# A transformer layer on one core: the attention's division in two items, staging ahead of two splits, and three tables of slots laid out anew

## The chip, the cores and the metric

One Trainium2 chip, one of its cores. The metric is the device time of one execution in microseconds (us). Three executions of the kernel before took 888.25, 890.67 and 891.51 us; the median is 890.67.

## The reference

Four sequences of 1024 tokens, 256 features, float32. A token's row is looked up, normalised and sent through an attention of 16 heads of width 16, whose scores are scaled and shifted by norms of the whole sequence's q, k and x; then a second normalisation and a feed-forward of two linear layers whose weights are ternary and whose inputs are rounded to 8 bits, with a GELU between them.

```python
h = take(projection, x)                                   # (4, 1024, 256)
q, k, v = split_heads(layernorm(h) @ W_qkv + b_qkv)
sim = -(q_row_2 - 2.0 * q @ k.T + k_col_2) / (fro_q * inf_xt)   # (4, 16, 1024, 1024)
h = h + (softmax(sim) @ v) @ W_proj + b_proj
h = h + bitlinear(gelu(bitlinear(layernorm(h), W1, b1)), W2, b2)
# bitlinear: ternary weights at their mean absolute value, rows at 127 / their largest value
```

## The kernel before

The work is a pipeline of rounds. Round b (b = 0 to 3) computes the attention of sequence b; beside it, round b prepares sequence b+1 (normalisation, q, k, v, the norms, and the staging of its first heads) and runs projection and feed-forward of sequence b-1. A round before (b = -1) prepares sequence 0 and a tail (b = 4) does the feed-forward of sequence 3.

**Slots.** A round has 64 slots: 4 groups of 4 heads (GROUP = 16 slots each), two halves of the queries in each, 8 key tiles in a half. In a slot s TensorE (PE) makes the scores of the slot, two pairs of heads in two products each (s_ps, L551), then multiplies the exponentials of slot s-1 with the values (o_ps, `values`, L501); ScalarE (ACT) takes the two exponentials of the slot (probs, L606, two instructions). PE's scores wait until ACT has read the same scores' buffer two pairs earlier. VectorE (DVE) takes a half's result out of PSUM (`take_o`, L1179) in the slots with s % 8 == 1.

**Items.** All other work is cut into items that tables hang onto slots: `FIRST` for round 0, `FULL` for round 1, `FULL_2` (the same without three items) for round 2, `LAST` for round 3. Every engine walks through the same table in order and executes its own part of each item, after its part of the slot. Nothing but semaphores ties an engine to the slot that another is in: an item's slot fixes its place in each engine's queue. Items with a product on PE use two PSUM banks (m_ps) in turn, as numbered units; PE may begin unit n when DVE has emptied unit n-2 (`unit_free`). Names: `xT` transposes the normalised rows; `qa`/`q`, `ka`/`k`, `va`/`v` are halves of the q, k, v products (one name alone does both halves); `sq`, `sk`, `absq`, `xsum`, `diag`, `qrow`, `stat` compute norms; `fold` makes scales of them; `split` writes q or k as a high and a low part to DRAM (parts_dram, 1 MB each; heads 0 to 7 are ("k", 0) and ("q", 0)); `stage` reads them back as the operands qh and kh of a group (16 DMAs, 2 MB); `gather` and `load` look rows up (POOL); `proj` is the projection; `xq`, `xqT`, `up`, `gelu`, `gq`, `gT`, `down` are the feed-forward of one tile of 128 tokens; `store` writes a sequence out; `wload`, `wabs`, `wsum`, `tern`, `wT` prepare the weights in round 0.

**The division.** Each o_ps holds the unnormalised output and the sums of the exponentials. For each group SP runs `divide` (L657) in slot 1 of the next group: it waits until both halves are out of PSUM, fetches the sums (16 KB, L661), copies the rows into attn (L666), waits for DVE's reciprocals (`invert`, L1113, in slot 2), sends them to DRAM (L670), waits for that and reads them back spread over the rows (a_div, L675). POOL multiplies (`normalise`, L813) once for two groups, in slots 35 and 3 of the next round. `proj` needs both products.

**What orders the work.** All of SP's DMAs go through one queue in program order: splits, stages, the division's DMAs, stores. In a slot SP does `divide`, then `stage(b, g + 1)`, then the table's items. The staging of the next round's first group is an item, ("stage", 0): in `FULL` it stands in slot 49 behind ("split", ("k", 1)), in `FIRST` in slot 48, one slot before `divide`. Its SP part waits at its start for both splits ahead of it to have landed.

Of the kernel before, what the change touches and what calls it, by code (L numbers as in the profile page):

```python
# [12 lines left out]
B, N, D = 4, 1024, 256  # L13
# [8 lines left out]
NG = H // GH  # L22
# [20 lines left out]
def table(*rows):  # L43
# [12 lines left out]


FULL = {
    0: [("xT", 0)], 1: [("xT", 1)], 3: [("xT", 2)], 4: [("xT", 3)], 5: [("qa", 0), ("q", 0)],
    6: [("ka", 0), ("k", 0)], 7: [("proj", 0)], 8: [("proj", 1)], 9: [("proj", 2)],  # L60
    10: [("proj", 3), ("proj", 4)], 11: [("proj", 5), ("proj", 6)], 12: [("proj", 7)],
# [3 lines left out]
    24: [("gelu", range(0, 4)), ("k", 1), ("qa", 3), ("q", 3)], 25: [("gq", 0), ("k", 2), ("k", 3)],  # L65
    29: [("sk", 1), ("sq", 0)], 30: [("sk", 0), ("gq", 1), ("sq", 1)], 31: [("xqT", 4), ("diag", 0)],
    32: [("gT", 0)], 33: [("gq", 2), ("down", 0)], 34: [("gT", 1)], 35: [("down", 1), ("gq", 3)],
    36: [("stat", 0)], 37: [("absq", 0), ("xsum", 0), ("v", 0)],
    38: [("xqT", 5), ("xq", 6), ("qrow", 0), ("xq", 7)], 39: [("qrow", 1)], 40: [("gT", 2)], 41: [("up", 4)],
    42: [("up", 5)], 43: [("gT", 3), ("base", 0)], 44: [("diag", 1), ("down", 2), ("xqT", 6)], 45: [("up", 6)],  # L70
    46: [("xqT", 7), ("stat", 1), ("down", 3), ("up", 7), ("gelu", range(4, 8))],
# [4 lines left out]
    63: [("down", 6), ("down", 7), ("store", 0)],  # L76
}


# [1 line left out]


FIRST = {
# [5 lines left out]
    25: [("norm", 1)], 28: [("base", 0), ("wabs", 0)], 29: [("sk", 0)], 30: [("sk", 1)], 32: [("diag", 0)],  # L89
    33: [("stat", 0)], 34: [("wsum", 0)], 35: [("diag", 1)], 39: [("wsum", 1)],  # L90
    40: [("stat", 1), ("fold", 0), ("split", ("k", 0))], 41: [("va", 0)], 42: [("v", 0)], 43: [("tern", 0)],
# [6 lines left out]
LAST = {
    9: [("proj", 0)], 10: [("proj", 1)], 11: [("proj", 2)], 12: [("proj", 3)], 13: [("proj", 4)],
    14: [("proj", 5)], 15: [("proj", 6)], 16: [("proj", 7)],  # L100
    22: [("rstd", 0), ("load", 0), ("xq", 0), ("xq", 1)], 23: [("xqT", 0), ("xqT", 1)],
    24: [("xq", 2), ("up", 0)], 25: [("up", 1), ("xq", 3)], 26: [("xqT", 2)], 27: [("xq", 4)], 28: [("xqT", 3)],
    29: [("up", 2), ("up", 3), ("xqT", 4), ("gelu", range(0, 4))],
    30: [("gq", 0), ("up", 4), ("gq", 1), ("gT", 0)], 31: [("xq", 5)], 32: [("gT", 1)],
    33: [("down", 0), ("gq", 2)], 34: [("xqT", 5)], 36: [("xq", 6)], 38: [("gq", 3)], 40: [("up", 5)],
    41: [("xqT", 6)], 45: [("xq", 7)], 46: [("base", 0)], 49: [("xqT", 7)],
    50: [("gT", 2), ("up", 6), ("up", 7), ("down", 1), ("gT", 3), ("gelu", range(4, 8))],
    51: [("down", 2), ("down", 3)], 53: [("gq", 4), ("gq", 5)], 54: [("gT", 4), ("gq", 6)], 55: [("gT", 5)],
    56: [("down", 4), ("gq", 7)], 57: [("gT", 6)], 58: [("down", 5)], 59: [("gT", 7)], 60: [("down", 6)],
    61: [("down", 7)], 62: [("store", 0)],  # L110
}

PRE_ITEMS = table(("stats", 0, 0), ("norm", 0, 0), *[("xT", u, 0) for u in range(4)], ("gather", 0, 0),
# [73 lines left out]
def block_kernel(nc, x, table, w_qkv, b_qkv, w_proj, b_proj, w1, b1, w2, b2, out):  # L187
# [3 lines left out]
    with ctx:  # L191
# [34 lines left out]
        xT = sb("xT", [P, DT, N])  # L226
# [389 lines left out]
        def _(sp):  # L616
# [37 lines left out]
                    sp.dma_start(q_buf[r + 48:r + 64, :, :], q_of[:, 1, :, :].rearrange("h d n -> d h n"))\  # L654
                      .then_inc(sem_in, 16)

            def divide(b, g):  # L657

                n = b * NG + g
                sp.wait_ge(o_read, HALVES * (n + 1))  # L660
                sp.dma_start(sums[:], o_sb[HD:P:32, :]).then_inc(sums_in, 16)  # L661
                if g == 0 and b > 0:
                    sp.wait_ge(unit_full, units_of_rounds(b) + ROUNDS[b][1][("proj", NT - 1)] + 1)
                for hh in range(GH):
                    r = (g % 2) * GH * HD + hh * HD
# [61 lines left out]
        def _(pool):  # L727
# [109 lines left out]
        def _(dve):  # L837
# [315 lines left out]
            def slot(b, s, carried):  # L1153
                g = s // GROUP
                if s == 0:
                    dve.wait_ge(fold_ready, b + 1)
                    pass_wait(dve, passed_dve)
                    dve_wide["now"] = dve.value_load(wide[0:1, 0:1], min_val=0, max_val=1)
                    row_maxima(b, 0)
                if s % NT == 1:  # L1160
                    if s > 1:
                        take_o(b, s // NT - 1)
                    elif b > 0:
                        take_o(b - 1, OGS - 1)
# [42 lines left out]
```

## Time and profile before

| | before |
|---|---|
| median of 3 executions | 890.67 us |
| the profiled execution | 887.26 us |
| its span, first to last instruction | 885.5 us |
| PE busy | 713.6 us (81%) |
| ACT busy | 556.6 us (63%) |
| DVE busy | 491.4 us (55%) |
| POOL busy | 161.9 us (18%) |
| mean granted TensorE clock | 0.925 of 2.4 GHz |

A busy PE in a profile is not a PE at its peak: matmuls are pipelined and their ends are modelled. An ACT row of "x2" is the two exponentials of one slot, and the number in brackets is what ACT idled before them, so the two numbers added are the duration of a slot, from the end of one slot's exponentials to the next's.

### The profile page before, as it was taken

The numbers are of one execution on the slowest core, as the hardware profiler recorded it, in microseconds if no ns is written. First come the engines' busy times: TensorE is split into PE (matmuls) and PEld (weight loads), VectorE is DVE, ScalarE is ACT, GpSimd is POOL, SyncE is SP. The second block draws the span as 40 slices with busy tenths as digits, with TensorE's granted clock in tenths as the row PEclk, the third lists the DMA queues.
The fourth block names the chain that finished last, engine by engine and source line by source line (L and its number), as shares of the span: only waits on it lengthen the run. The fifth ranks groups of instructions, "written<-read, shape, count | busy, mean of one in ns | idle before, by whom it ended". The sixth has DMA issues, their size and how long they took to land.

```text
span 885.5 us, 11820 instructions
## 1 busy us (share of the span) xinstructions
PE 713.6 (81%) x4293; PEld 267.3 (30%) x4308; DVE 491.4 (55%) x1123; ACT 556.6 (63%) x570; POOL 161.9 (18%) x156
## 2 busy tenths in 40 slices
PE   0770499999499999998879999998699989974554
PEld 0330132223133423343324233333233232423232
DVE  5584214837212568766814677686014682734995
ACT  0000377888377679888656788796488899960231
POOL 4410134120001230350110500400013212001100
PEclk9995699999699999999989999999799999997575
DMA  4104972655726153623764261515861624110001
GB/s 137 47 2 132 228 164 77 92 96 126 118 96 104 29 112 43 106 62 111 138 169 66 71 97 43 78 40 154 180 111 46 122 53 71 24 61 13 1 1 48
DMA packets 31875, 76.78 MB, mean 87 GB/s; under 512 B 12609, under 2 KB 14273, under 8 KB 31297
## 3 DMA queue, kind: packets, MB, share of 16 engines
q1 hardware_dynamic: 27648, 66.50, 37.5%
q0 software_dynamic: 3072, 8.39, 3.4%
q10 hardware_dynamic: 1088, 1.05, 0.4%
q8 instruction: 37, 0.61, 0.3%
q14 instruction: 30, 0.24, 0.1%
HBM read 49.69 MB, written 21.76 MB: 81 GB/s over the span
## 4 chain that ended last, share of the span: by engine, by line
PE 52%; DVE 13%; ACT 11%; DMA 8%; SPq 5%; issue 3%; POOL 0%; DVEq 0%; POOLq 0%
PE o_ps L501 19%; PE s_ps L551 15%; ACT probs L606 10%; PE m_ps L426 5%; DMA qh<-parts_dram 4%; PE m_ps L457 3%; DMA sums<-o_sb 3%; PE m_ps L487 2%; PE m_ps L472 2%; DVE hid L1094 2%; DVE sg L1050 2%; PE m_ps L435 1%; DMA parts_dram<-work 1%; DVE hid L1054 1%; PE m_ps L480 1%
## 5 line engine op out<-in xcount | busy, mean ns | idle before, releaser
L606 ACT ACTIVATE probs<-s_ps 128x1024 f32<-128x1024 f32 x512 | 491.7, 1023 | 204.0 <-PE s_ps L551 202.4
L501 PE MATMUL o_ps<-probs,vs 128*32 128x512 f32 x2048 | 275.7, 611 | 0.3 <-ACT probs L606 0.3
L551 PE MATMUL s_ps<-qh,kh 64*128 64x512 f32 x1024 | 214.8, 473 | 64.5 <-DMA qh<-parts_dram 52.3
L551 PEld LDWEIGHTS s_ps<-qh,kh 64*128 64x128 f32 x1024 | 87.0, 186 | 230.4 <-ACT probs L606 150.9
L426 PE MATMUL m_ps<-xT,wqkv 128*128 128x512 f32 x128 | 65.5, 634 | 1.3 <-DVE xT L929 0.8
L809 POOL COPY vs<-vn 128x512 f32<-128x512 f32 x16 | 10.1, 628 | 304.2 <-PE o_ps L501 150.7
L501 PEld LDWEIGHTS o_ps<-probs,vs 128*32 128x32 f32 x2048 | 40.4, 108 | 80.3 <-issue 79.1
L592 ACT ACTIVATE hid<-hid 128x1024 f32<-128x1024 f32 x32 | 31.8, 1048 | 43.8 <-DVE hid L1094 43.7
L1094 DVE SCALAR_TENSOR_TENSOR hid<-m_ps,sx,b_row 128x512 f32<-128x512 f32 x64 | 45.3, 745 | 21.5 <-PE m_ps L472 21.0
L940 DVE TENSOR_SCALAR qk<-m_ps,bqk 128x512 f32<-128x512 f32 x32 | 23.8, 749 | 49.1 <-PE m_ps L426 48.8
L457 PE MATMUL m_ps<-wp,attn 128*128 128x256 f32 x128 | 35.7, 414 | 11.8 <-POOL attn L818 11.8
L1179 DVE COPY o_sb<-o_ps 128x512 f32<-128x512 f32 x32 | 21.9, 683 | 41.3 <-PE o_ps L501 41.3
L802 POOL TENSOR_TENSOR h<-h,b_row 128x256 f32<-128x256 f32 x32 | 23.5, 740 | 103.9 <-DVE xq L1055 103.9
L929 DVE COPY xT<-m_ps 128x512 f32<-128x512 f32 x16 | 11.1, 691 | 56.1 <-PE m_ps L419 56.1
L818 POOL TENSOR_TENSOR attn<-attn,a_div 128x1024 f32<-128x1024 f32 x8 | 19.2, 2402 | 122.4 <-DMA a_div<-inv_dram 122.4
L487 PE MATMUL m_ps<-w2T,gqT 128*128 128x256 bf16 x256 | 35.4, 287 | 7.1 <-DVE gqT L1104 2.7
L472 PE MATMUL m_ps<-w1T,xqT 128*128 128x512 bf16 x113 | 37.3, 446 | 4.7 <-issue 2.2
L754 POOL DMA_INDIRECT xn<-in_L_tok_projection,idx x32 | 31.0, 968 | 50.8 <-DVE xT L929 35.9
L1050 DVE TENSOR_REDUCE sg<-hid 128x1 f32<-128x1024 f32 x32 | 38.6, 1206 | 0.0
L1063 DVE TENSOR_TENSOR h<-m_ps,h 128x256 f32<-128x256 f32 x32 | 13.3, 414 | 40.9 <-PE m_ps L457 40.9
L426 PEld LDWEIGHTS m_ps<-xT,wqkv 128*128 128x128 f32 x128 | 22.3, 194 | 44.5 <-issue 29.1
L586 ACT ACTIVATE work<-qk 128x2048 f32<-128x2048 f32 x4 | 7.7, 1914 | 44.5 <-DVE qk L940 44.5
(115 smaller groups left out, 687.2 us busy)
## 6 DMA issues: line engine op xcount, KB each, us to landing
parts_dram<-work SPq DMA_DIRECT2D x32, 512.0 KB
qh<-parts_dram SPq DMA_DIRECT2D x96, 128.0 KB
kh<-parts_dram SPq DMA_DIRECT2D x32, 256.0 KB
kh<-parts_dram SPq DMA_DIRECT2D x32, 128.0 KB
attn<-o_sb SPq DMA_DIRECT2D x64, 64.0 KB, 2.4
a_div<-inv_dram SPq DMA_DIRECT2D x64, 64.0 KB, 2.2
out_h<-h SPq DMA_DIRECT2D x4, 1024.0 KB, 8.7
kh<-parts_dram SPq DMA_DIRECT2D x32, 112.0 KB
```

The source lines that it names most:

```text
L426: last = nc.tensor.matmul(bank, wqkv[:, dh, col:col + P], xT[:, dh, j * HALF:(j + 1) * HALF], start=(dh == 0), stop=(dh == DT - 1))
L457: last = nc.tensor.matmul(bank[:, 0:D], attn[:, k, arg * P:(arg + 1) * P], wp[:, k, :], start=(k == 0), stop=(k == DT - 1))
L472: last = nc.tensor.matmul(m_ps[:, (local + c) % 2, :], xqT[:, arg % 2, k, :], w1T[:, k, c * HALF:(c + 1) * HALF], start=(k == 0), stop=(k ...
L487: last = nc.tensor.matmul(bank[:, 0:D], gqT[:, arg % 2, k, :], w2T[:, k, :], start=(k == 0), stop=(k == HT - 1))
L501: last = nc.tensor.matmul(o_ps[32 * hh:32 * hh + 32, og % 2, :], vs[og // HALVES % 2][:, j, hh, :], probs[:, s % 2, hh, :], start=(j == 0) ...
L551: last = nc.tensor.matmul(s_ps[:, n % 2, a, :], kh[g % 2][r, p, j * P:(j + 1) * P], qh[g % 2][r, p, half * HALF:(half + 1) * HALF], start= ...
L592: nc.scalar.activation(hid[:, t % 4, :], hid[:, t % 4, :], ACT.Gelu).then_inc(gelu_done, 1)
L606: nc.scalar.activation(probs[:, s % 2, 2 * p:2 * p + 2, :], s_ps[:, n % 2, :, :], ACT.Exp).then_inc(exp_done, 1)
L754: nc.gpsimd.indirect_dma_start(out=dst[:, t, :], out_offset=None, in_=table, in_offset=bass.IndirectOffsetOnAxis(ap=idx[:, b, t:t + 1], ax ...
L940: V.tensor_scalar(qk[:, w, i, j * HALF:(j + 1) * HALF], bank, bqk[:, 2 * w + i:2 * w + i + 1], None, ALU.add).then_inc(unit_free, 1)
L1050: op(V.tensor_reduce(scales[:, 0:1], src, AX.X, ALU.max, apply_absolute_value=True))
L1094: V.scalar_tensor_tensor(out=hid[:, t % 4, c * HALF:(c + 1) * HALF], in0=m_ps[:, (first[it] + c) % 2, :], scalar=sx[:, t, 3:4], in1=b1_row ...
```

## The change

1. `divide` is cut in two. `rows_out` (wait for both halves, sums out, rows into attn) stays in slot 1 of the next group. `inverses_in` (wait for the reciprocals, out to DRAM, back as a_div) moves to slot 8 of that group (`LATER`), DVE's `invert` from slot 2 to slot 8, and POOL's product for groups 0 and 1 from slot 35 to slot 43. For the last group of a round, all stays in the next round's slots 1 to 3.
2. ("stage", 0) comes in slot 49 in front of ("split", ("k", 1)) (slot 53) in `FULL`, and in slot 50, behind the division's first part and in front of both last splits (slot 58), in `FIRST`.
3. `FIRST`, `FULL` and `LAST` are laid out anew. The items are the same. The tables of the opening round and of the tail are not touched.

```diff
+LATER = 8
...
 FULL = {
-    0: [("xT", 0)], 1: [("xT", 1)], 3: [("xT", 2)], 4: [("xT", 3)], 5: [("qa", 0), ("q", 0)],
...
-    46: [("xqT", 7), ("stat", 1), ("down", 3), ("up", 7), ("gelu", range(4, 8))],
-    47: [("gq", 4), ("v", 1), ("fold", 0), ("v", 2)], 48: [("split", ("k", 0)), ("gq", 5), ("split", ("q", 0))],
-    49: [("split", ("k", 1)), ("gT", 4), ("stage", 0), ("gather", 0)], 52: [("gq", 6)],
-    54: [("gT", 5), ("gq", 7)], 55: [("va", 3)], 56: [("v", 3)], 57: [("down", 4), ("stats", 1)],
-    58: [("gT", 6)], 59: [("split", ("q", 1)), ("down", 5)], 60: [("gT", 7)], 62: [("norm", 1)],
-    63: [("down", 6), ("down", 7), ("store", 0)],
+    3: [("xT", 0)], 4: [("xT", 1)], 5: [("xT", 2)], 6: [("xT", 3)], 7: [("proj", 0)], 8: [("proj", 1)],
+    9: [("proj", 2), ("proj", 3)], 10: [("proj", 4), ("proj", 5), ("proj", 6)], 11: [("proj", 7), ("rstd", 0)],
+    12: [("ka", 0)], 13: [("xq", 0), ("k", 0)], 14: [("xq", 1), ("k", 1)], 15: [("xqT", 0), ("xqT", 1)],
+    16: [("xsum", 0), ("xq", 2), ("qa", 0), ("xq", 3)], 17: [("q", 0)], 18: [("qa", 1)],
+    19: [("sk", 0), ("q", 1)], 20: [("up", 0)], 21: [("up", 1)], 22: [("xqT", 2), ("xq", 4)],
+    23: [("xqT", 3), ("sq", 0)], 24: [("up", 2)],
+    25: [("up", 3), ("gelu", range(0, 4)), ("qa", 2), ("xq", 5), ("q", 2), ("gq", 0), ("qa", 3), ("q", 3)],
+    26: [("k", 2)], 27: [("gq", 1), ("xqT", 4), ("load", 0)], 28: [("gT", 0)], 29: [("gq", 2), ("gT", 1)],
+    30: [("sq", 1), ("k", 3)], 31: [("down", 0)], 32: [("sk", 1), ("down", 1), ("xqT", 5)],
+    33: [("up", 4), ("absq", 0)], 34: [("xq", 6), ("v", 0)], 35: [("gq", 3), ("qrow", 0)],
+    36: [("diag", 0), ("qrow", 1)], 37: [("up", 5)], 38: [("xqT", 6), ("gT", 2)], 39: [("xq", 7), ("up", 6)],
+    40: [("gT", 3), ("xqT", 7)], 41: [("diag", 1), ("up", 7)],
+    42: [("gelu", range(4, 8)), ("down", 2), ("stat", 0), ("v", 1), ("base", 0)],
+    43: [("down", 3), ("v", 2), ("stat", 1)], 44: [("fold", 0)], 45: [("split", ("k", 0))], 46: [("gather", 0)],
+    48: [("split", ("q", 0))], 49: [("stage", 0)], 51: [("gq", 4), ("gq", 5), ("gT", 4)],
+    52: [("gT", 5), ("gq", 6)], 53: [("va", 3), ("split", ("k", 1))], 54: [("v", 3)],
+    55: [("gq", 7), ("down", 4)], 56: [("down", 5)], 57: [("gT", 6)], 58: [("down", 6)],
+    59: [("gT", 7), ("split", ("q", 1))], 60: [("down", 7)], 61: [("stats", 1)],
+    63: [("store", 0), ("norm", 1)],
...
 FIRST = {
-    47: [("split", ("q", 0)), ("tern", 1)], 48: [("stage", 0)], 49: [("va", 1)], 50: [("v", 1)],
-    51: [("wT", 0)], 52: [("wT", 1)], 53: [("split", ("k", 1)), ("wT", 2)], 54: [("va", 2)],
-    55: [("split", ("q", 1)), ("v", 2)], 56: [("wT", 3)], 57: [("va", 3)], 58: [("v", 3)],
...
+    31: [("tern", 0), ("load", 0)], 34: [("k", 3)], 35: [("qrow", 0)], 36: [("sk", 1), ("wT", 0)],
+    37: [("wT", 1), ("diag", 0), ("base", 0)], 38: [("qrow", 1), ("tern", 1), ("xsum", 0)], 39: [("va", 0)],
+    40: [("v", 0), ("diag", 1)], 41: [("stat", 0)], 42: [("stat", 1)],
+    43: [("wT", 2), ("fold", 0), ("split", ("k", 0))], 44: [("va", 1)], 45: [("v", 1)], 46: [("va", 2)],
+    47: [("v", 2)], 48: [("va", 3), ("split", ("q", 0))], 49: [("v", 3)], 50: [("wT", 3), ("stage", 0)],
+    51: [("norm", 1)], 58: [("split", ("k", 1)), ("split", ("q", 1))],
...
 LAST = {
-    9: [("proj", 0)], 10: [("proj", 1)], 11: [("proj", 2)], 12: [("proj", 3)], 13: [("proj", 4)],
+    7: [("proj", 0)], 8: [("proj", 1)], 9: [("proj", 2)], 10: [("proj", 3)], 11: [("proj", 4)],
...
-            def divide(b, g):
+            def rows_out(b, g):
...
+            def inverses_in(b, g):
+
+                n = b * NG + g
                 sp.wait_ge(sums_inv, n + 1)
...
             def slot(b, s, carried):
                 g = s // GROUP
                 if s % GROUP == 1:
                     if g > 0:
-                        divide(b, g - 1)
+                        rows_out(b, g - 1)
                     elif b > 0:
-                        divide(b - 1, NG - 1)
+                        rows_out(b - 1, NG - 1)
+                        inverses_in(b - 1, NG - 1)
                     if g + 1 < NG:
                         stage(b, g + 1)
+                elif s % GROUP == LATER and g > 0:
+                    inverses_in(b, g - 1)
                 carried()
...
-                elif s == 2 * GROUP + 3:
+                elif s == 2 * GROUP + LATER + 3:
                     normalise(b, 0)
...
                 carried()
-                if s % GROUP == 2 and g > 0:
+                if s % GROUP == LATER and g > 0:
                     invert(b, g - 1)
```

## Rows read from the trace of the kernel before

**Rows 1.** Windows by round and tail: each engine's busy us, PEclk, DMA share, GB/s.
```profile
100.77:265.58 164.81, 149.07 (x888) 48.22 (x886) 63.90 (x120) 124.38 (x129) 29.16 (x24) 0.95 0.57 121
265.58:449.77 184.19, 169.44 (x1066) 63.55 (x1070) 117.74 (x277) 137.76 (x143) 40.62 (x36) 0.99 0.47 93
449.77:635.61 185.84, 170.22 (x1066) 63.46 (x1068) 112.15 (x252) 137.76 (x141) 30.10 (x26) 0.98 0.46 92
635.61:790.75 155.14, 147.07 (x970) 50.16 (x972) 76.40 (x181) 135.67 (x140) 26.58 (x24) 0.99 0.39 76
790.75:885.52 94.77, 45.69 (x213) 24.94 (x216) 63.51 (x163) 17.84 (x17) 10.04 (x11) 0.66 0.06 18
```

**Rows 2.** Waits: who waited for whom, us in total, times, longest us.
```profile
PE s_ps L551 <- DMA qh<-parts_dram: 52.3, 3, 37.5
DVE sums L1116 <- DMA sums<-o_sb: 32.8, 10, 16.9
```

**Rows 3.** Timeline of ACT: start us, us, instruction, count, idle before.
```profile
208.17 3.77 ACT L606 ACTIVATE probs<-s_ps 128x1024 f32<-128x1024 f32 x4 [0.20 <-PE s_ps L551]
...
360.81 1.94 ACT L606 ACTIVATE probs<-s_ps 128x1024 f32<-128x1024 f32 x2 [0.27 <-PE s_ps L551]
...
126.70 1.94 ACT L606 ACTIVATE probs<-s_ps 128x1024 f32<-128x1024 f32 x2 [0.78 <-PE s_ps L551]
...
296.27 1.94 ACT L606 ACTIVATE probs<-s_ps 128x1024 f32<-128x1024 f32 x2 [1.65 <-PE s_ps L551]
...
330.96 1.94 ACT L606 ACTIVATE probs<-s_ps 128x1024 f32<-128x1024 f32 x2 [0.69 <-PE s_ps L551]
...
339.42 1.94 ACT L606 ACTIVATE probs<-s_ps 128x1024 f32<-128x1024 f32 x2
```

**Rows 4.** Timeline of SP, DVE, PE and ACT in round 0, slots 50 to 54.
```profile
221.66 0.31 SPq L641 DMA_DIRECT2D kh<-parts_dram  x1
...
228.26 0.60 SPq L661 DMA_DIRECT2D sums<-o_sb  x1
...
238.82 0.35 DVE L1116 RECIPROCAL sums<-sums 128x32 f32<-128x32 f32 x1 [16.86 <-DMA sums<-o_sb]
...
239.78 1.04 PE L413 MATMUL m_ps<-ident_bf,h 128*128 128x128 bf16 x8 [12.37 <-DVE w1T L898]
...
241.58 1.94 ACT L606 ACTIVATE probs<-s_ps 128x1024 f32<-128x1024 f32 x2 [13.43 <-PE s_ps L551]
```

**Rows 5.** The same at the end of round 1, SP, DVE and ACT.
```profile
413.21 1.35 SPq L661 DMA_DIRECT2D sums<-o_sb  x1
...
424.57 1.33 SPq L700 DMA_DIRECT2D parts_dram<-work  x2
426.07 2.54 SPq L641 DMA_DIRECT2D kh<-parts_dram  x1
...
415.50 0.69 DVE L1002 CAST work<-qk 128x1024 fp32r<-128x1024 f32 x1 [3.87 <-DMA parts_dram<-work]
...
420.96 0.35 DVE L1116 RECIPROCAL sums<-sums 128x32 f32<-128x32 f32 x1 [2.90 <-DMA sums<-o_sb]
...
419.71 1.94 ACT L606 ACTIVATE probs<-s_ps 128x1024 f32<-128x1024 f32 x2 [2.23 <-PE s_ps L551]
...
449.77 1.94 ACT L606 ACTIVATE probs<-s_ps 128x1024 f32<-128x1024 f32 x2 [8.97 <-PE s_ps L551]
```

**Rows 6.** Timeline of DVE and POOL: the division at the start of round 3.
```profile
637.92 0.69 DVE L1179 COPY o_sb<-o_ps 128x512 f32<-128x512 f32 x1 [10.62 <-PE o_ps L501]
...
642.58 0.35 DVE L1116 RECIPROCAL sums<-sums 128x32 f32<-128x32 f32 x1 [3.96 <-DMA sums<-o_sb]
...
647.97 2.38 POOL L818 TENSOR_TENSOR attn<-attn,a_div 128x1024 f32<-128x1024 f32 x1 [9.30 <-DMA a_div<-inv_dram]
```

**Rows 7.** Windows: round 3's first slot, and slots 43 to 47 of it.
```profile
635.61:638.63 3.02, 3.02 (x14) 0.70 (x12) 0.69 (x1) 1.94 (x3) 0.57 (x1) 0.50 0.52 213
738.57:748.37 9.80, 9.44 (x60) 2.57 (x60) 0.00 (x0) 9.51 (x11) 5.13 (x2) 1.00 0.24 38
```

More of the change, by code:

```diff
@@ L58 @@
 FULL = {
-    0: [("xT", 0)], 1: [("xT", 1)], 3: [("xT", 2)], 4: [("xT", 3)], 5: [("qa", 0), ("q", 0)],
-    6: [("ka", 0), ("k", 0)], 7: [("proj", 0)], 8: [("proj", 1)], 9: [("proj", 2)],
-    10: [("proj", 3), ("proj", 4)], 11: [("proj", 5), ("proj", 6)], 12: [("proj", 7)],
[3 rows of a table removed]
[L65 to L70, printed above, removed]
-    46: [("xqT", 7), ("stat", 1), ("down", 3), ("up", 7), ("gelu", range(4, 8))],
[4 rows of a table removed]
-    63: [("down", 6), ("down", 7), ("store", 0)],
+    3: [("xT", 0)], 4: [("xT", 1)], 5: [("xT", 2)], 6: [("xT", 3)], 7: [("proj", 0)], 8: [("proj", 1)],
+    9: [("proj", 2), ("proj", 3)], 10: [("proj", 4), ("proj", 5), ("proj", 6)], 11: [("proj", 7), ("rstd", 0)],
[4 rows of a table added]
+    25: [("up", 3), ("gelu", range(0, 4)), ("qa", 2), ("xq", 5), ("q", 2), ("gq", 0), ("qa", 3), ("q", 3)],
[5 rows of a table added]
+    42: [("gelu", range(4, 8)), ("down", 2), ("stat", 0), ("v", 1), ("base", 0)],
[5 more added lines that the diff above has]
+    63: [("store", 0), ("norm", 1)],
 }
@@ L83 @@
 FIRST = {
[5 rows of a table removed]
-    25: [("norm", 1)], 28: [("base", 0), ("wabs", 0)], 29: [("sk", 0)], 30: [("sk", 1)], 32: [("diag", 0)],
-    33: [("stat", 0)], 34: [("wsum", 0)], 35: [("diag", 1)], 39: [("wsum", 1)],
-    40: [("stat", 1), ("fold", 0), ("split", ("k", 0))], 41: [("va", 0)], 42: [("v", 0)], 43: [("tern", 0)],
[3 rows of a table removed]
[6 rows of a table added]
+    37: [("wT", 1), ("diag", 0), ("base", 0)], 38: [("qrow", 1), ("tern", 1), ("xsum", 0)], 39: [("va", 0)],
+    40: [("v", 0), ("diag", 1)], 41: [("stat", 0)], 42: [("stat", 1)],
+    43: [("wT", 2), ("fold", 0), ("split", ("k", 0))], 44: [("va", 1)], 45: [("v", 1)], 46: [("va", 2)],
@@ L95 @@
+    47: [("v", 2)], 48: [("va", 3), ("split", ("q", 0))], 49: [("v", 3)], 50: [("wT", 3), ("stage", 0)],
+    51: [("norm", 1)], 58: [("split", ("k", 1)), ("split", ("q", 1))],
 }
 LAST = {
-    9: [("proj", 0)], 10: [("proj", 1)], 11: [("proj", 2)], 12: [("proj", 3)], 13: [("proj", 4)],
-    14: [("proj", 5)], 15: [("proj", 6)], 16: [("proj", 7)],
-    22: [("rstd", 0), ("load", 0), ("xq", 0), ("xq", 1)], 23: [("xqT", 0), ("xqT", 1)],
-    24: [("xq", 2), ("up", 0)], 25: [("up", 1), ("xq", 3)], 26: [("xqT", 2)], 27: [("xq", 4)], 28: [("xqT", 3)],
@@ L103 @@
[L103 to L108, printed above, removed]
@@ L109 @@
-    56: [("down", 4), ("gq", 7)], 57: [("gT", 6)], 58: [("down", 5)], 59: [("gT", 7)], 60: [("down", 6)],
-    61: [("down", 7)], 62: [("store", 0)],
+    7: [("proj", 0)], 8: [("proj", 1)], 9: [("proj", 2)], 10: [("proj", 3)], 11: [("proj", 4)],
+    12: [("proj", 5)], 13: [("proj", 6)], 14: [("proj", 7), ("rstd", 0)], 15: [("xq", 0)], 19: [("xq", 1)],
+    20: [("xqT", 0), ("xqT", 1)], 21: [("xq", 2), ("up", 0)], 22: [("up", 1)], 23: [("xqT", 2), ("xq", 3)],
+    24: [("xq", 4)], 27: [("xqT", 3)], 28: [("up", 2), ("up", 3), ("gelu", range(0, 4)), ("xqT", 4), ("gq", 0)],
@@ new lines @@
+    29: [("up", 4), ("xq", 5), ("gT", 0)], 30: [("gq", 1)], 31: [("xq", 6)], 33: [("load", 0)],
+    34: [("xqT", 5)], 35: [("gT", 1)], 36: [("up", 5)], 37: [("xqT", 6), ("gq", 2)], 39: [("gq", 3)],
+    43: [("xq", 7)], 46: [("xqT", 7)], 47: [("up", 6), ("down", 0), ("up", 7), ("gelu", range(4, 8))],
+    48: [("gT", 2), ("down", 1), ("gT", 3), ("gq", 4), ("down", 2), ("down", 3)], 50: [("gq", 5)],
+    51: [("gT", 4)], 52: [("gq", 6), ("gT", 5)], 53: [("down", 4)], 54: [("gq", 7), ("down", 5)],
@@ L111 @@
+    55: [("gT", 6)], 56: [("down", 6)], 57: [("gT", 7)], 58: [("down", 7)], 60: [("base", 0)],
+    62: [("store", 0)],
 }
@@ L712, in slot @@
                     if g > 0:
-                        divide(b, g - 1)
+                        rows_out(b, g - 1)
                     elif b > 0:
-                        divide(b - 1, NG - 1)
+                        rows_out(b - 1, NG - 1)
+                        inverses_in(b - 1, NG - 1)
                     if g + 1 < NG:
                         stage(b, g + 1)
+                elif s % GROUP == LATER and g > 0:
+                    inverses_in(b, g - 1)
                 carried()
             def close():
-                divide(B - 1, NG - 1)
+                rows_out(B - 1, NG - 1)
+                inverses_in(B - 1, NG - 1)
             run(setup, items_of, slot, close, sp)
```

13 rows, old and new, of tables (FIRST, FULL) are left out of this document.

## The prediction

> **What bounds the kernel now.** I read the windows by round first [rows 1]. The reader is to see that in rounds 1 and 2 PE is busy for 169.4 of 184.2 us and 170.2 of 185.8, ACT for 137.8, DVE for 118 and 112: PE is the bound, and some 15 us a round are not its work. Round 0 has the same pattern (149.1 of 164.8, at a mean clock of 0.95). Round 3 has 147.1 of 155.1, and the tail is 94.8 us long. The wait table then says where PE stood still: for qh from DRAM three times, 52.3 us together; 37.5 of them are the kernel's opening, so the other two, at the ends of rounds 1 and 2, are 14.8 us. DVE stood 32.8 us for the sums' DMA, once for 16.9 [rows 2].
>
> Next I price a slot. Busy time plus the idle before it gives, from ACT's timeline [rows 3]: a slot without a product of an item on PE 1.98 us (3.77 + 0.20 for two), with a small one (gT, wT, qrow) 2.21, with one 2.72, with two 3.59; so one more product costs 0.87. Four GELUs with two table loads make 8.46 us of their slot (330.96 to 339.42), 10.5 with the slot behind it, and in that time PE can do up to six or seven products.
>
> By these prices I add up the tables. FULL before: 17 bare slots (33.7), 10 small (22.1), 27 with one (73.4), 6 with two (21.5), two GELU pairs (21.0): 171.7 us. FIRST: 30, 6, 26 and 2 slots, no GELU: 150.6. LAST: 39, 5 and 16, and two pairs: 152.8. The rounds measured 164.8, 184.2, 185.8 and 155.1 [rows 1]. So what the waits cost is 14.2, 12.5, 14.1 and 2.3 us, 43.1 in all; I have to find them one by one.
>
> **Round 0's stop.** SP waits at ("stage", 0) for two splits to land, issues its 16 DMAs from 221.66, and only at 228.26 the sums. That 16 KB DMA lands behind 2 MB of the same queue, 10.6 us later. DVE stands at `invert` for it for 16.86 us, the transposed weights wait behind it in PSUM, PE waits 12.37, ACT 13.43 [rows 4]. That is 13.2 more than a small slot's 0.27, and with the slot behind it, at half clock, the round's 14.2 is explained. After: the sums go at slot 49, before the stage at 50, and DVE asks for them in slot 56, six slots or 12 us later. Only FIRST's ("split", ("q", 0)), 1 MB, is ahead of them. I take the whole 13.7 us out and leave 0.5.
>
> **Rounds 1 and 2, ends.** Here `divide` comes in slot 49 first: sums at 413.21; DVE comes late since ("split", ("k", 1)) must wait 3.87 us for its ring of DRAM parts to land, then 2.90 for the sums; SP is held by `sums_inv`, sends the inverses, then 1 MB of split k1 at 424.57, and the stage's first DMA goes at 426.07, 13 us after the sums. PE's next round waits for its landing; ACT idles 8.97 us [rows 5] where a slot with two products has 1.65, so 7.3 us. DVE's lateness shows as ACT's idle 2.23 at 419.71 [rows 5] in place of 0.3 to 0.8; two such slots and their neighbours make some 4 us; the rest, about 1, is the first slot at half clock, 3.02 in place of 1.98 [rows 7]. After: k0 is split in slot 45, q0 in 48, each as soon as DVE reaches it; SP issues sums and rows, then the stage, and neither the reciprocals nor k1's 1 MB stand in front. From slot 49 to the round's end there are 15 slots, by the prices 35 us. The stage's journey before, from 426.07 until the scores could go, was 22.8 us with k1's megabyte and the gather's in it. Even begun 7 us into slot 49 (the rows' DMAs issue slowly on a full queue) it lands 5 us early. DVE asks for k1's ring in slot 53, for the reciprocals in 56. I take out 11.3 and 12.9 us and leave 1.2 a round for the new order's own small waits.
>
> **The layout itself.** FULL after: 17 bare, 10 small, 28 with one, 4 with two, one with three (4.46), two pairs: 171.8. FIRST has the same counts as before, 150.6. LAST has one slot with a product fewer: 152.0, and I leave it 1.5. The items are the same, so moving them is worth nothing (0.1 and -0.8 us); it works only by which waits it meets. The first GELU of FULL gets up 3 into its own slot, but GELU 3 is the last of four that wants it, and two full products more stand beside the GELUs, which ACT's 8.46 us covers; uncovered they would cost 0.87 each half. I looked for DVE's lag behind PE: fold and two splits now fall in seven bare slots (44 to 50), where before they fell with two gq and a third split, so the lag that made PE wait in slots 55 to 58 is small.
>
> **The queues that are moved past.** SP's `inverses_in` in slots 24, 40 and 56 waits for DVE; behind it on SP stand only the splits of slots 45 and 59. POOL's product of 2.38 us [rows 6] in slot 43 stands ahead of the gather of slot 46, whose rows are wanted in 61. `take_o` in slots 25, 41 and 57 waits for rows that left eight slots before. These I cost at nothing; without that cover, a late inverse costs its own 2 to 5 us once per round.
>
> **The sum.** After: 151.1 + 173.0 + 173.0 + 153.5 = 650.6 us for the rounds against 689.9, so 39.3 less; opening and tail unchanged. Against the profiled execution's own 887.26 (span 885.5) that is 848.0. It lay 3.4 below the median of 890.67; so the forecast for the median is 851.5. Bounds: if not one us of waits is left, 43.1 + 0.8 go, 847; if the new order leaves waits of 4 us in each round, 39.3 falls by 12, 863.
>
> **Rivals.** (a) The projection waits. proj comes in slot 7 of LAST in place of 9, and in FULL the slots 0 to 6 shrink from 19 us to 16.8. The chain from `take_o` to POOL's product took 12.4 us in round 3 (637.92 to 650.35), 3.96 of it DVE's wait for the sums [rows 6]. It starts some 2.3 us into the round, so it ends at 14.7; proj in LAST comes at 7 x 1.98 = 13.9 plus its slot's own 1.7, so 15.6. The margin is 0.9 us, and new is that split q1 and the store, 2 MB, leave only 6 us before. Were the sums to take the 10.6 us of rows 4, PE would wait 5.7 us in round 3 and 2 to 3 in rounds 1 and 2, with a slot or two at half clock: 10 us back, 861. For it: the margin; against it: the wait before was in a full queue too, and shorter.
> The Trainium skill (DMA: Bandwidth & Descriptors, Queues, rings and completion order) says that a DMA's semaphore rises only after all earlier writes of the same DMA engine, of whatever queue, have landed; the 10.6 us for 16 KB agree, and by this rule the gather of slot 46 delays the sums too. It speaks for (a).
> (b) The stage is still late at the ends of rounds 1 and 2, since its megabytes and not its place set the landing; then 7.3 us and a slow slot come back twice: 851.5 + 17 = 868. Against it: the 35 us above.
> (c) Slower than before: PE's clock falls in the long bare stretches, slots 51 to 63 of FIRST, 44 to 50 of FULL, 0 to 6 of LAST. At half clock a slot took 3.02 us against 1.98 [rows 7], 1.04 more. There are 104 bare slots; all of them would give 108 us, 960. It decides from 38 slots at half clock on; by 43 the kernel is slower. Against it: slots 43 to 47 of round 3 are bare and have clock 1.00 [rows 7], PE busy 9.44 of 9.80 us.
> The Trainium skill (TensorE: Matmul & The Clock Gate, A second HAM failure mode: psum-queue depth-cycling) tells of a kernel in which short pauses between groups of matmuls made the clock swing between its two levels. The row above, with pauses in each slot and full clock, doesn't show it.
> (d) The change doesn't do what it says: PE's stops have other causes than SP's order, and the waits move to the next DMA. Within 0.5% then, 890. Against it: each of the three stops ends in a semaphore that the change makes earlier.
>
> **How the numbers follow.** The forecast's own case, 846 to 857, has 0.72; (a) 0.12, (b) 0.08, (c) 0.03, (d) 0.03; 0.02 is left for some other loss that leaves it still faster. The range is 846 to 864: it takes in (a) and small waits, and leaves out (b), (c) and (d). Faster by over 0.5% (4.5 us, about what a measurement of this kernel can tell from no change) has 0.94, within it 0.03, slower 0.03.
>
> **What would show it.** In the profile after, PE's wait for qh has one case in place of three, and 37.5 us; DVE's for the sums is some 10 us in all, with no case over 5; PE's for DVE at w1T is gone; the windows of the rounds read 151, 173, 173 and 153; the tail 95. Rounds 1 and 2 at PE busy 165 to 170 mean that the layout is neutral. The prediction is wrong if PE waits for POOL's attn in slot 7, if qh is waited for a second time, or if the clock falls where no stop is.

## The result, and the profile after

The changed kernel's median is 869.18 us (866.76 to 870.90) against 891.09 (888.25 to 892.99): a ratio of 0.9758, 95% interval 0.9726 to 0.9789. It is faster by 21.9 us. The forecast was 851.5, 39.3 less than the median before, and its range ended at 864. The profiled execution took 870.90 us, its span 869.2.

The windows by round of the kernel after, with the same columns as [rows 1]:

```profile
102.13:253.73 151.60, 147.57 (x888) 47.71 (x886) 66.37 (x120) 124.42 (x130) 30.95 (x24) 0.99 0.58 117
253.73:431.00 177.27, 170.71 (x1068) 63.79 (x1068) 117.31 (x269) 138.41 (x142) 41.41 (x36) 0.99 0.50 99
431.00:610.22 179.22, 171.69 (x1068) 64.10 (x1068) 116.46 (x261) 138.49 (x143) 30.56 (x26) 0.98 0.48 97
610.22:774.22 164.00, 149.35 (x974) 51.60 (x974) 76.32 (x181) 135.75 (x141) 26.38 (x24) 0.96 0.40 80
774.22:869.20 94.98, 47.58 (x216) 25.20 (x216) 63.53 (x163) 17.83 (x17) 10.04 (x11) 0.64 0.06 18
```

Round 0 and the tail are as forecast (151.1 and 94.8). Rounds 1 and 2 took 177.3 and 179.2 for 173.0, and round 3 took 164.0 for 153.5, 9 us more than before. So 21 us stand over the forecast's sum, and the waits of the kernel after name them:

```profile
PE s_ps L553 <- DMA qh<-parts_dram: 38.2, 1, 38.2
DVE sums L1126 <- DMA sums<-o_sb: 41.1, 5, 12.8
PE m_ps L459 <- POOL attn L828: 20.0, 4, 11.9
PE m_ps L421 <- DVE xT L939: 8.8, 2, 5.4
```

Against [rows 2]: the scores wait for qh once in place of three times, and the stage is in time. But DVE's wait for the sums has grown from 32.8 to 41.1 us, PE waits for POOL's product (11.9 of the 20.0 are the tail's, which was there before), and PE waits for xT, which stands behind `invert` on DVE. The start of round 3 shows the way there; SP first:

```profile
596.93 1.35 SPq L706 DMA_DIRECT2D parts_dram<-work  x2
598.38 1.57 SPq L676 DMA_DIRECT2D inv_dram<-sums  x1
609.72 2.33 SPq L681 DMA_DIRECT2D a_div<-inv_dram  x4
612.09 1.20 SPq L706 DMA_DIRECT2D parts_dram<-work  x2
613.34 2.63 SPq L713 DMA_DIRECT2D out_h<-h  x1
616.01 1.60 SPq L663 DMA_DIRECT2D sums<-o_sb  x1
...
624.78 0.34 SPq L676 DMA_DIRECT2D inv_dram<-sums  x1
```

DVE, POOL and PE in the same stretch:

```profile
601.79 0.74 DVE L1005 TENSOR_SCALAR work<-qk,scol 128x1024 fp32r<-128x1024 f32 x1
602.57 1.28 DVE L1007 SCALAR_TENSOR_TENSOR work<-qk,scol,work 128x1024 fp32r<-128x1024 f32 x1
...
611.85 0.69 DVE L1189 COPY o_sb<-o_ps 128x512 f32<-128x512 f32 x1 [7.46 <-PE o_ps L503]
624.40 0.35 DVE L1126 RECIPROCAL sums<-sums 128x32 f32<-128x32 f32 x1 [11.86 <-DMA sums<-o_sb]
...
629.83 2.34 POOL L828 TENSOR_TENSOR attn<-attn,a_div 128x1024 f32<-128x1024 f32 x1 [17.24 <-DMA a_div<-inv_dram]
...
632.32 2.05 PE L459 MATMUL m_ps<-wp,attn 128*128 128x256 f32 x4 [6.78 <-POOL attn L828]
```

Read it from the top. In slot 56 SP sends the inverses of group 2 (598.38). They stand in the queue behind the stage and split k1 and land 11.3 us after their issue; until then SP may not read them back (609.72). Meanwhile DVE has finished split q1 (603.85) and `down` 7, but SP issues q1 only at 612.09 and the store at 613.34. These 2 MB are then right in front of the last group's sums (616.01), which reach DVE 8.4 us later. From `take_o` (611.85) to POOL's finished product (632.17) it takes 20.3 us, where [rows 6] had 12.4. PE comes for it in slot 7 and waits; that slot took 11.04 us and the next, which PE began at half clock (it was granted from 627.3 to 637.6), 3.90, where 2.72 each is their price.

### The profile page after: what moved, and what is told of

It reads as the page before. It is cut to its first block, busy times and chain, and to the rows that moved or that the text cites. A ratio compares the mean times of both kernels' runs of the same rounds, so it can differ in the third digit from the quotient of the medians.

```text
span 869.2 us, 11835 instructions
## 1 busy us (share of the span) xinstructions
PE 719.7 (83%) x4308; PEld 269.6 (31%) x4308; DVE 497.6 (57%) x1123; ACT 558.1 (64%) x570; POOL 164.7 (19%) x156
## 3 DMA queue, kind: packets, MB, share of 16 engines
q1 hardware_dynamic: 27648, 66.50, 38.2%
## 4 chain that ended last, share of the span: by engine, by line
PE 48%; DMA 14%; DVE 10%; ACT 10%; SPq 7%; issue 3%; POOL 1%; DVEq 0%; POOLq 0%
PE o_ps L503 17%; PE s_ps L553 13%; ACT probs L608 8%; DMA inv_dram<-sums 5%; PE m_ps L428 4%; DMA parts_dram<-work 4%; PE m_ps L459 3%; DMA sums<-o_sb 3%; PE m_ps L474 2%; PE m_ps L489 2%; PE m_ps L437 2%; SPq L706 2%; DVE hid L1104 2%; DMA qh<-parts_dram 1%; SPq L681 1%
## 5 line engine op out<-in xcount | busy, mean ns | idle before, releaser
L553 PE MATMUL s_ps<-qh,kh 64*128 64x512 f32 x1024 | 215.9, 472 | 47.9 <-DMA qh<-parts_dram 38.2
L553 PEld LDWEIGHTS s_ps<-qh,kh 64*128 64x128 f32 x1024 | 87.3, 186 | 217.8 <-ACT probs L608 151.9
L421 PE MATMUL m_ps<-ident,xn 128*128 128x128 f32 x64 | 13.7, 366 | 36.2 <-DVE xn L931 27.4
L474 PE MATMUL m_ps<-w1T,xqT 128*128 128x512 bf16 x128 | 40.4, 443 | 1.6 <-DVE xqT L1095 0.8
L459 PEld LDWEIGHTS m_ps<-wp,attn 128*128 128x128 f32 x128 | 24.4, 206 | 40.9 <-issue 33.5
```

What stands on the lines that cost most here:

```text
L459: last = nc.tensor.matmul(bank[:, 0:D], attn[:, k, arg * P:(arg + 1) * P], wp[:, k, :], start=(k == 0), stop=(k == DT - 1))
L474: last = nc.tensor.matmul(m_ps[:, (local + c) % 2, :], xqT[:, arg % 2, k, :], w1T[:, k, c * HALF:(c + 1) * HALF], start=(k == 0), stop=(k ...
L553: last = nc.tensor.matmul(s_ps[:, n % 2, a, :], kh[g % 2][r, p, j * P:(j + 1) * P], qh[g % 2][r, p, half * HALF:(half + 1) * HALF], start= ...
```

## The experiments

Each experiment's median is of its own four or five executions, and its ratio is to the kernel before, run beside it, which had 889.5 to 891.0. "The changed kernel" is 869.2. "Rounds" are the four rounds of the profiled execution, in us. Theory H: SP's hold in slot 56 makes the rounds' starts late, by putting q1 and the store right in front of the sums. Theory L: the new tables ask for xT and the projection too early, whatever the queue does.

**e1, the store moved out of the way.**

```diff
-    63: [("store", 0), ("norm", 1)],
+    63: [("norm", 1)],
...
+            def store_late(beta):
+                r = beta + 1
+                sp.wait_ge(unit_free, units_of_rounds(r) + ROUNDS[r][1][("down", NT - 1)] + 1)
+                sp.dma_start(out_v[beta], h2[beta % 2][:]).then_inc(out_done, 16)
...
+                if s == 20 and b >= 2:
+                    store_late(b - 2)
```

> The changed kernel, but the store of sequences 0 and 1 (1 MB each) is issued by SP in slot 20 of the round after, not in slot 63, just ahead of the sums of the last group. Theory H (SP stands in slot 56 until the inverses of group 2 have landed behind the stage and split k1; split q1 and the store are issued only then, 8 us late, in front of the sums of the last group, whose landing everything at a round's start waits for): the sums at the starts of rounds 2 and 3 have 1 MB less in front of them and land about 5 us sooner, round 1's start (no store there) is as it was: 9 us less than the changed kernel, 860. Theory L (the new tables simply ask for xT in slot 3 and the projection in slot 7 too early, whatever is in the queue): no change by more than 2 us, 869.

Measured: 864.12 us, ratio 0.9710 (0.9681 to 0.9739), 5 us less by the medians. Rounds: 151.8, 177.1, 177.2, 162.6; round 1's start, which has no store, is unchanged. The rounds account for 3.4 us of it, 2.0 and 1.4 in rounds 2 and 3; the opening, which the edit doesn't touch, was 3.4 us shorter in this profile. So the megabyte in front of the sums counts, but for less than half of the 9 us expected: q1 still leaves late.

**e2, no hold.** SP sends group 2's inverses in slot 56 and goes on; it waits for them and reads them back behind slot 63.

```diff
                 elif s % GROUP == LATER and g > 0:
-                    inverses_in(b, g - 1)
+                    if g < NG - 1:
+                        inverses_in(b, g - 1)
+                    else:
+                        inverses_out(b, g - 1)
                 carried()
+                if s == SLOTS - 1:
+                    inverses_back(b, NG - 2)
```

> The changed kernel, but SP doesn't stand in slot 56: the inverses of group 2 go out to DRAM there as before, and SP waits for their landing and reads them back only behind the last item of slot 63. Theory H: split q1 goes as soon as DVE has it, the store 2 us after, some 8 us sooner than now; the queue is empty some 7 us sooner, DVE's waits for the sums at the three round starts fall from 12.1, 12.8 and 11.9 us to 3 to 5, PE's stop in slot 7 of round 3 (9.5 us) and the stops in slots 5 to 7 of rounds 1 and 2 (5 and 7 us) shrink by 15 to 18 in all: 852. Theory Q (the 2 MB stand in front of the sums anyway, hold or not): only 3 to 6 us less, 865. Theory L: 869.

Measured: 848.91 us, ratio 0.9543 (0.9511 to 0.9575), 20 us less than the changed kernel. Rounds: 152.3, 171.7, 173.1, 154.2, within 1.3 us each of what the forecast had for the change itself (151.1, 173.0, 173.0, 153.5). SP's timeline of e2 at the same place, and the wait that is left:

```profile
582.71 1.35 SPq L713 DMA_DIRECT2D parts_dram<-work  x2
584.16 1.52 SPq L680 DMA_DIRECT2D inv_dram<-sums  x1
589.54 1.19 SPq L713 DMA_DIRECT2D parts_dram<-work  x2
590.77 0.47 SPq L720 DMA_DIRECT2D out_h<-h  x1
```
```profile
DVE sums L1138 <- DMA sums<-o_sb: 21.6, 5, 6.6
```

q1 goes 5.4 us after the inverses in place of 13.7, the store 6.6 after in place of 15.0. The longest wait for sums falls from 12.8 to 6.6 us, and the slots left well over their price in rounds 1 to 3 are slot 7 of round 2, with 4.07, and of round 3, with 3.71. Theory L falls: the tables are the same.

**e10, the hold put back alone.**

```diff
                         inverses_out(b, g - 1)
+                        sp.wait_ge(inv_out, (b * NG + g) * 16)
```

> e2 with SP's wait put back alone: in slot 56 SP again stands until the inverses of group 2 have landed, but reads them back only behind slot 63, as in e2. Tells the hold from the place of the four DMAs that read back. Theory H: as the changed kernel, 867 to 870, with the sums' waits at 12 us. If the four DMAs' place in the queue was the cause: as e2, 849.

Measured: 866.61 us, ratio 0.9743 (0.9712 to 0.9774). Against e2's 848.91 (the kernel before, beside them, at 889.5 there and 890.9 here) one wait instruction on SP is worth 17.7 us. Rounds 2 and 3 are as in the changed kernel (178.9 and 164.5), with waits for the sums of up to 11.8 us:

```profile
DVE sums L1139 <- DMA sums<-o_sb: 35.8, 5, 11.8
```

Round 1 is not: 172.5 in place of 177.3, though round 0 took 153.4 in place of 151.6, since PE began round 1's scores 1.6 us late, for a reason that the profile doesn't name. Rounds 0 and 1 together are 2.9 us under the changed kernel and 1.9 over e2. In e10 both last splits go out there before the four DMAs that read the inverses back, in the changed kernel behind them. So the hold alone is shown as the cause in rounds 2 and 3; at round 1's start it is the smaller part, and the rest goes with the place of the four DMAs.

**e3, part 1 alone** (new division, the three old tables).

> Part 1 alone: the new division (inverses in slot 8 of the group, product in slot 43) with the three tables of before. Theory H: round 0's stop of 13 us shrinks to about 2, since DVE asks for the sums six slots later; at the ends of rounds 1 and 2 the stage goes 3 to 4 us sooner, no longer behind the reciprocals; the hold in slot 56 is there, but PE waits for the stage anyhow and the projection comes two slots later in round 3: 873. Theory L (the tables cost what is lost): 891 less the three stops of before, 855.

Measured: 871.67 us, ratio 0.9822 (0.9768 to 0.9876). Rounds: 151.0, 183.3, 184.3, 155.9. Round 0's stop is gone by part 1 alone, and of its pieces the later `invert` is the one that DVE had stood at; the ends of rounds 1 and 2 still wait for qh, 47.9 us in three waits, 4.4 less than before. Theory H had 873, theory L 855. One of the four executions took 879.5 us, the others 870.4 to 872.6.

**e4, parts 2 and 3 alone** (new tables, the old division).

> Parts 2 and 3 alone: the three new tables with the division of before, all in slots 1 and 2 of the next group (product in slot 35). The stage of the next round then stands behind the whole division, but split k1, split q1 and the store are not held by it. Theory H: in slots 49 and 50 the stage loses 3 us, PE loses 0 to 3 a round by it; round 0's stop is gone, since the sums are ahead of the stage; the starts of rounds cost 1 to 3 us each in place of 5 to 9: 853 to 857, so the moved inverses are worth less than nothing. Theory L: 869 or more, since tables ask for xT and the projection as early.

Measured: 884.06 us, ratio 0.9931 (0.9907 to 0.9955). A miss by 27 us or more. Rounds: 157.0, 188.9, 187.2, 155.1; in rounds 1 and 2 slot 51 alone took 15.7 and 13.9. From the timelines of SP, DVE and PE in e4:

```profile
398.08 1.82 SPq L661 DMA_DIRECT2D sums<-o_sb  x1
...
409.62 0.35 DVE L1116 RECIPROCAL sums<-sums 128x32 f32<-128x32 f32 x1 [14.02 <-DMA sums<-o_sb]
...
413.22 1.01 PE L480 MATMUL m_ps<-ident_bf,gq 128*128 128x128 bf16 x8 [12.43 <-DVE gq L1055]
```

With `invert` in slot 50, DVE stands 14.0 us for sums that lie behind 2 MB of split k0 and q0, and gq 4 of slot 51 stands behind `invert`. I had looked only at SP. Round 0 lost 5.4 us by something else, slot 42 at 8.0 us: POOL's product in its old slot runs straight into ("base", 0), and beside the two DVE's work for `diag` stood (the last section has the rows). What the expectation had right is the round starts: slot 7 took 2.8 to 3.2 us, and round 3 155.1. So the two halves of the division seem to have opposite signs: `invert` in slot 50 has DVE stand up to 14.0 us in rounds 1 and 2, and SP's `inverses_in` in slot 56 makes the starts late. That is argued from e4's rows and from e2; no run moves `invert` or `inverses_in` alone.

**e6, part 2 undone alone** (split k1 before the stage again, in slot 49 of rounds 1 and 2).

```diff
-    48: [("split", ("q", 0))], 49: [("stage", 0)], 51: [("gq", 4), ("gq", 5), ("gT", 4)],
-    52: [("gT", 5), ("gq", 6)], 53: [("va", 3), ("split", ("k", 1))], 54: [("v", 3)],
+    48: [("split", ("q", 0))], 49: [("split", ("k", 1)), ("stage", 0)], 51: [("gq", 4), ("gq", 5), ("gT", 4)],
+    52: [("gT", 5), ("gq", 6)], 53: [("va", 3)], 54: [("v", 3)],
```

> The changed kernel with split k1 back in slot 49 in front of the stage (rounds 1 and 2; round 0 as changed): what part 2 alone is worth. Theory that the place matters (1 MB ahead of the stage in one queue): DVE waits a few us in slot 49 for k0's landing, gq 4 comes later, the stage lands 5 us later and just misses the next round's first scores: 3 to 8 us more per round, 875 to 885. Theory that the queue is full either way and the stage's landing has slack: within 1 us of the changed kernel, 869.

Measured: 876.63 us, ratio 0.9842 (0.9804 to 0.9879), 7.5 us more than the changed kernel. Rounds 1 and 2: 191.4 and 183.4, with 13.9 and 11.9 us in slot 51: DVE waits up to 9.7 us for its ring, gq comes late. qh is in time even so. Part 2 is worth its place by DVE's queue, not by the stage's landing. Round 3 fell from 164.0 to 155.0, and slot 5 of round 2 from 8.49 to 2.30: while PE is held up in slot 51, SP's late DMAs have time to land. The stop had moved, in part.

**e7, the sums by POOL's DMA queue.** The 16 KB no longer stand behind SP's megabytes.

```diff
-                sp.dma_start(sums[:], o_sb[HD:P:32, :]).then_inc(sums_in, 16)
...
+            def sums_out(n):
+                pool.wait_ge(o_read, HALVES * (n + 1))
+                pool.wait_ge(inv_out, n * 16)
+                nc.gpsimd.dma_start(sums[:], o_sb[HD:P:32, :]).then_inc(sums_in, 16)
```

> The changed kernel, but the sums' 16 KB go out by POOL's own DMA queue and not behind the splits and the store in SP's. If a DMA is late because its own queue is served in order, DVE's wait for the sums at the round starts falls from 12 us to 2 to 4, the stops in slot 5 of rounds 1 and 2 (4 and 6 us) go, while the inverses still stand behind the 2 MB in SP's queue, so that the stop in slot 7 of round 3 stays: 860. If the landing is told only after what other queues have under way on the same DMA engines, the waits fall little: 867.

Measured: 878.65 us, ratio 0.9856 (0.9807 to 0.9904), 9.5 us more than the changed kernel. Both theories missed. DVE's wait for the sums did fall, to 8.6 us at round 1's start and 3.0 at round 2's, and the stops in slot 5 are gone. But slot 7 then took 11.6, 12.5 and 11.8 us in rounds 1 to 3: the rows into attn and the inverses still stand in SP's queue (SP's four DMAs of rows alone took 8.5, 7.9 and 7.6 us to issue). POOL's product ended 23.9, 24.8 and 22.8 us after the round's start, 0.6 to 1.6 us later than in the changed kernel, and PE only got to the wait sooner. The clock was at half for 10.2 us at each of the three starts, where the changed kernel had 3.4, 6.8 and 10.2. Here a shorter wait bought nothing, as it wasn't the last.

**e8, the projection two slots later in round 3** (slots 9 to 16).

> The changed kernel with the projection of round 3 in slots 9 to 16, as before the change, in place of 7 to 14: the other remedy, in the table. The chain from o_sb to POOL's product takes 20.3 us there; two bare slots are 4 us, so if the product's time doesn't move the stop of 9.5 us in round 3 shrinks to 5 or 6, and the slots behind stay free of it: 865. If the stop came from the queue's being served only while PE stands (it doesn't), nothing changes: 869.

Measured: 865.88 us, ratio 0.9719 (0.9681 to 0.9757). Round 3 fell from 164.0 to 158.8, slot 9 took 5.85 us. As expected, since POOL's product ended 21.8 us after the round's start, as in the changed kernel (22.0).

**e5, e2 and e1 together.**

> SP not standing in slot 56 (as in e2) and the store of sequences 0 and 1 in slot 20 of the next round (as in e1). In e2 DVE still waited up to 6.6 us for the sums, and slot 7 of round 2 took 4.07 in place of 2.72. Theory H with both causes (hold and megabytes in front of the sums): the last of it goes, 1 to 2 us less than e2, 847. Theory of the hold alone: as e2, 849, and the store in slot 20 now stands in front of nothing.

Measured: 845.89 us, ratio 0.9499 (0.9462 to 0.9537); rounds 152.1, 171.3, 171.4, 153.6. The longest wait for sums is 4.9 us and there is no stop left between 99.8 us and the tail; the granted clock is 1.00 in all four rounds but the first 3 us. The same kernel once more (e12):

> e5 once more, in the same call as the one above for a fair pair: 846, round 0 at 152.

Measured: 846.06 us, ratio 0.9497 (0.9479 to 0.9515).

**e9, base later in round 0.** What was left over the slots' prices in round 0 stood in slot 42.

```diff
-    37: [("wT", 1), ("diag", 0), ("base", 0)], 38: [("qrow", 1), ("tern", 1), ("xsum", 0)], 39: [("va", 0)],
+    37: [("wT", 1), ("diag", 0)], 38: [("qrow", 1), ("tern", 1), ("xsum", 0)], 39: [("va", 0)],
...
-    43: [("wT", 2), ("fold", 0), ("split", ("k", 0))], 44: [("va", 1)], 45: [("v", 1)], 46: [("va", 2)],
+    43: [("wT", 2), ("fold", 0), ("split", ("k", 0))], 44: [("va", 1)], 45: [("v", 1)], 46: [("va", 2), ("base", 0)],
```

> e5 with POOL's base item of round 0 in slot 46 in place of 37. In round 0 POOL waits 9.5 us for the looked-up rows and adds 4.6 us of base in front of the square root that fold waits for, and slot 42 takes 3.6 to 4.3 us in place of 2.72 in every kernel with the new tables. Theory: that wait goes, 1.5 us less than e5, 844.5. If slot 42's length is of another cause: 846 as e5.

Measured: 848.44 us, ratio 0.9526 (0.9503 to 0.9549): not less than e5. Rounds: 152.5, 173.2, 171.4, 153.6. Slot 42 is at 2.72 us, but slot 48 takes 3.55, and the reason is in the timelines of POOL and DVE:

```profile
212.65 4.58 POOL L822 TENSOR_TENSOR h<-h,bp 128x2048 f32<-128x2048 f32 x1
```
```profile
212.64 0.16 DVE L1046 TENSOR_TENSOR st<-st 128x16 f32<-128x16 f32 x1
212.72 4.54 DVE L1047 TENSOR_TENSOR st<-st 128x16 f32<-128x16 f32 x1
217.18 0.16 DVE L1048 TENSOR_TENSOR st<-st 128x16 f32<-128x16 f32 x1
```

Round 1 is 1.9 us over e5's: there DVE waited 8.2 us for the sums, and slot 7 took 4.65. Why the sums were late in this profile is open.

**e11, base where DVE has nothing to do** (e5 with ("base", 0) of round 0 in slot 54, and POOL's wait for slot 51's values in front).

> e5 with round 0's base item in slot 54 and POOL made to wait there until slot 51's values are done, so that its 4.6 us of adding fall where DVE has no item. In the changed kernel a DVE operation of one column (stat<-pair) took 2.27 us in place of 0.16 while POOL ran base, and in e9, with base later, one of 16 columns inside fold took 4.54 us in place of 0.17 for exactly as long. Theory C (while POOL adds, DVE's operations with two inputs in SBUF stand): no such operation over 2 us in round 0 but those beside POOL's product, slots 42 and 48 both take 2.72, round 0 falls from 152.1 to 150.8, 1.3 us less than e5. If those long operations had another cause, they stay.

Measured: 845.30 us, ratio 0.9483 (0.9467 to 0.9499); round 0 is 150.8 in place of 151.9, as the expectation had it (the slots' prices add up to 150.6), and slots 42 and 48 take 2.72 each. The medians of e11 and e12 differ by 0.8 us, less than their spread (844.05 to 846.24 and 844.84 to 847.16); the gain is shown by round 0 of the profiles, not by the medians. Its median is the lowest of all, 24 us under the changed kernel.

## Why the prediction was wrong

**Right: the bound and the slots' prices.** Pricing a slot by its products gave round 0 after (151.1 for 151.6), and the four rounds of e2 within 1.3 us each. A little of that is luck: the 0.5 us left for round 0 covered a loss in slot 42 (3.61 us for 2.72) that the prediction had not seen. The layout as such is neutral, as said: e5 has the new tables, and its four rounds are within 1.6 us of the price of their items.

**Right: the stops of before and what removes them.** The three waits for qh became one (38.2 us; forecast 37.5), PE's wait for w1T is gone, the tail is at 95.0. e3 shows that round 0's 13.8 us came by part 1, as said. For rounds 1 and 2 my picture was half of it: I counted DVE's waits of before, 3.87 us for the ring and 2.90 for the sums, and e4 shows that in the new tables, without the later `invert`, DVE would stand 14 us there.

**Wrong: "SP's `inverses_in` in slots 24, 40 and 56 waits for DVE; behind it on SP stand only the splits of slots 45 and 59."** This term was put at nothing ("These I cost at nothing"), and without cover at "2 to 5 us once per round". Two things were missed. The item waits for DVE and then for its own DMA's landing, and in slot 56 that DMA stands behind the stage, and in rounds 1 and 2 behind split k1 too: it landed after 10.2, 13.6 and 11.3 us in rounds 0 to 2. And behind it on SP stood the store of slot 63 too, not only the split. I listed the queue and did not put the stage's 2 MB, which I had just priced at some 10 us for [rows 4], in front of a wait in the same queue. e10 prices the wait in slot 56 at 17.7 us.

**Wrong in size: rival (a).** Its mechanism is what happened: sums behind q1 and the store, the projection of slot 7 waiting for POOL. I gave it 0.12, and 10 us in all. Its margin of 0.9 us in round 3 rested on a chain of 12.4 us; the chain took 20.3. I took for its start q1 and the store leaving "only 6 us before" the round, but SP issued them 1.9 and 3.1 us into it. It cost 9.5 us in round 3 (slots 7 and 8 over 2.72 each), and 5 and 7 in rounds 1 and 2 (slots 5 to 7 over 2.72 each), there mostly through DVE: the reciprocal stood in front of xT, so PE stopped already in slot 5 for xT. That second path I had not seen.

**Rivals (b), (c) and (d)** did not occur. For (c): in e5 the long bare stretches, up to 13 slots, ran at a granted clock of 1.00 throughout, full speed, so in this kernel the pauses within a slot do not lower it. Within the changed kernel's rounds, behind the first 3 us, it fell at the three starts and once beside a GELU pair of round 3 (692.2 to 695.6), where PE had just stood 2.05 us; never in a bare stretch without a stop.

The sum, corrected: 39.3 us, less 9.5, 5 and 7 at the starts, is 18, and the four rounds together fell by 17.9 (690.0 to 672.1). The profiled executions differ by less, 16.4 (887.26 to 870.90), since the opening took 1.4 us longer after. The medians differ by more, 21.9: the profiled execution before was the fastest of its kernel and the one after the slowest.

## What to carry to other kernels

A wait for a DMA's landing costs what stands in front of that DMA in its queue, and then delays all that is issued behind it by the same engine; so when a send-and-wait step is moved, write down the queue's bytes at the new place and every later issue of that engine up to the round's end. Moving such a step as a whole only moves the wait; here the win lay in cutting it into issue and wait and putting other issues between the two (e2). And a shortened wait pays only if it was the last to end: e7 cut the sums' wait and lost.

## What the runs showed of the hardware

**POOL can hold a DVE operation for a whole instruction.** In e9 an operation of 16 columns on DVE took 4.54 us in place of 0.17, until POOL's addition of 4.58 us had ended; in the changed kernel one of a single column took 2.27 us in place of 0.16 under the same POOL instruction. In e4 the four operations of `diag` took 7.13 us beside POOL's product and addition, and 0.86 without them:

```profile
191.69 2.37 POOL L818 TENSOR_TENSOR attn<-attn,a_div 128x1024 f32<-128x1024 f32 x1 [2.98 <-DMA a_div<-inv_dram]
194.03 4.56 POOL L793 TENSOR_TENSOR h<-h,bp 128x2048 f32<-128x2048 f32 x1
```
```profile
191.93 7.13 DVE L968 TENSOR_SCALAR work<-ident,stat 128x128 f32<-128x128 f32 x4
...
206.59 0.86 DVE L968 TENSOR_SCALAR work<-ident,stat 128x128 f32<-128x128 f32 x4
```

Not every DVE operation is held. In round 1 of e11 POOL's addition ran from 375.12 to 379.66, and beside it DVE's additions out of PSUM took their 0.48 and 0.69 us and its reductions their 0.42 and 0.18; beside the product that follows a reciprocal took its 0.25, and the next operation, of 16 columns and from SBUF, 2.0. In round 0 of e11 POOL adds where DVE is idle, and only a DVE operation beside POOL's product of 2.37 us is long (2.33 us, one of 16 columns). Moving base within DVE's busy stretch (e9) moved the loss and kept it. The Trainium skill (SBUF — State Buffer, SBUF: two separate sides) says that the two share one pair of ports as an exclusive lock, which an operation holds for its whole length, and that DVE takes part in it only in a mode that uses two ports or with two inputs from SBUF. The rows agree with the lock; all that were held read from SBUF, but in which mode they ran no row here shows.

**A queue of one's own is not a free path.** In e7 the 16 KB of sums, issued by POOL, took up to 11.8 us to land. At round 1's start they took 8.3, and DVE waited 8.6 us, while SP had 2 MB of splits on the way (254.51 to 260.49; the sums were issued at 256.54). At round 2's start they took 2.7: there POOL issued them at 438.59, 0.7 us before SP's next megabyte. The Trainium skill (DMA: Bandwidth & Descriptors, Queues, rings and completion order) says that a completion is written only after all earlier writes of the same DMA engine, across its queues; both starts agree with that.

**A full queue holds the issuer.** SP issued the four DMAs of rows in 2.4 to 2.5 us where no split or store stood in front of them (round 1's slots 17 and 33 of the changed kernel) and in 6.0 to 8.5 where 1 to 2 MB had just been issued (the round starts of the changed kernel and of e7), so late data also makes for late issue.
